# Attention over 2048 tokens in two halves, q, k and gate products by seven block products, shared expert and routing inside the same loop, and a gather that skips empty slots

**Trace summary.** The page is one execution under the profiler, slowest core; times in us unless marked ns, Lnnn a source line. Parts: engine busy times, 40 slices in busy tenths (PEclk is TensorE's granted clock), DMA queues, the critical chain, the costliest instruction groups (busy, mean ns, idle before and its releaser), DMA issues. The chain is left out here.

```text
span 2804.6 us, 38618 instructions
## 1 busy us (share of the span) xinstructions
PE 2684.2 (96%) x14446; PEld 2285.2 (81%) x14446; DVE 1172.1 (42%) x2075; ACT 961.6 (34%) x1822; POOL 623.5 (22%) x542
## 2 busy tenths in 40 slices
PE   6999999999999999999999999999999978859999
PEld 4888888888888888888888888888887667747777
DVE  5333333333333333333333333333365557645553
ACT  3233333333333333333333323333332147623332
POOL 3021211112121212121211212121211557631110
PEclk9999999999999999999999999999999999979999
DMA  5000101010000000000101010000000169931100
GB/s 202 1 14 30 43 0 43 0 43 7 36 7 36 7 36 7 36 21 22 43 0 43 0 43 7 36 7 36 27 1 20 48 214 327 299 112 31 46 31 30
DMA packets 44319, 139.53 MB, mean 50 GB/s; under 512 B 7393, under 2 KB 11233, under 8 KB 42098
## 3 DMA queue, kind: packets, MB, share of 16 engines
q1 hardware_dynamic: 35602, 114.14, 11.3%
q0 software_dynamic: 8672, 24.79, 3.3%
HBM read 114.25 MB, written 24.78 MB: 50 GB/s over the span
## 5 line engine op out<-in xcount | busy, mean ns | idle before, releaser
L225 PE MATMUL proj<-xh,wh 128*128 128x512 f32 x1568 | 637.4, 407 | 1.2 <-PEq L104 1.2
L227 PE MATMUL proj<-xh,wl 128*128 128x512 f32 x1568 | 615.8, 393 | 0.0
L226 PE MATMUL proj<-xl,wh 128*128 128x512 f32 x1568 | 610.9, 390 | 0.0
L681 POOL TENSOR_TENSOR sqacc<-sqacc,sq 128x512 f32<-128x512 f32 x128 | 165.5, 1293 | 926.0 <-ACT sq L556 923.6
L227 PEld LDWEIGHTS proj<-xh,wl 128*128 128x128 f32 x1568 | 294.5, 188 | 66.9
L630 DVE TENSOR_TENSOR vl<-vt,vh 128x256 fp32r<-128x256 f32 x128 | 54.4, 425 | 692.8 <-ACT vh L547 692.7
L226 PEld LDWEIGHTS proj<-xl,wh 128*128 128x128 f32 x1568 | 295.9, 189 | 55.1
L225 PEld LDWEIGHTS proj<-xh,wh 128*128 128x128 f32 x1568 | 295.4, 188 | 53.8 <-issue 1.3
L226 PE MATMUL proj<-wl,xh 128*128 128x256 f32 x1024 | 289.8, 283 | 0.0
L227 PE MATMUL proj<-wh,xl 128*128 128x256 f32 x1024 | 289.7, 283 | 0.0
L225 PE MATMUL proj<-wh,xh 128*128 128x256 f32 x1024 | 289.4, 283 | 0.0
(11 more groups left out here) (308 smaller groups left out, 4613.4 us busy)
## 6 DMA issues: line engine op xcount, KB each, us to landing
wraw<-in_w_pairs_dram SPq DMA_DIRECT2D x16, 2048.0 KB, 7.7
eraw<-in_ex_dram SPq DMA_DIRECT2D x31, 513.0 KB, 7.0
y_slots<-ey SPq DMA_DIRECT2D x31, 512.0 KB, 6.4
eraw<-in_ex_dram SPq DMA_DIRECT2D x31, 256.0 KB, 6.7
wraw<-in_o_pairs_dram SPq DMA_DIRECT2D x15, 512.0 KB, 3.2
draw<-in_decay_dram SPq DMA_DIRECT2D x16, 384.0 KB, 8.1
l_raw<-in_l_w_dram SPq DMA_DIRECT2D x28, 192.0 KB, 6.1
acc<-in_x_dram SPq DMA_DIRECT2D x16, 256.0 KB, 4.9
```

The source lines that it names most:

```text
L225: pe.matmul(out, wh, mh, start=start and i == 0, stop=False)
L226: pe.matmul(out, wh, ml, start=False, stop=False)
L227: ins = pe.matmul(out, wl, mh, start=False, stop=stop and i == n - 1)
L681: pool.tensor_tensor(sqacc[:, c], sqacc[:, c], sq[:], ALU.add).then_inc(p_sq, 1)
```

**Timings so far.**

| what | value |
|---|---|
| time, median of 3 runs | 2811.45 us (2809.99 to 2811.62) |
| the profiled execution's own time | 2806.5 us |
| span of the profile | 2804.6 us |
| TensorE matmul busy | 2684.2 us (96%) |
| VectorE, ScalarE, GpSimd busy | 1172.1, 961.6, 623.5 us |
| mean granted TensorE clock | 0.984 |
| DMA moved | 139.53 MB |

**Computes.**

```python
xn = layernorm(x)
q, k, v = silu(xn @ qkv_w.T) by head          # 512 -> 32 heads x 3 x 128
attn    = decayed causal attention(q, k, v)    # no softmax, decay table by head
normed  = norm_w * attn * rsqrt(mean(attn**2) + eps)
y       = sigmoid(xn @ gate_w.T) * normed @ out_w.T
idx     = two best experts by softmax(xn @ router_w + b) + bias, in the two best groups
z       = sum over idx of score * (silu(xn@w1+b1) * (xn@w2+b2) @ w3 + b3)   # and the shared expert
x       = x + y + z
```

**Modification.** The function with the loop over pairs and the blocks before and after it are replaced by one, `attention`, which runs its whole loop twice, for 1024 tokens each time. The 512 features and the 1024 tokens of a product for q, k, gate or the shared expert are cut in two: a 2 x 2 by 2 x 2 block product, which before took eight block products and now takes seven, of sums and differences of blocks (`FACTORS`). The sums of weights are formed by GpSimd, those of tokens by VectorE, those of results by ScalarE copies and VectorE additions; three PSUM banks instead of two hold projections. A pair's weights are loaded, combined and split once in each half. The values product is now made in plain float32 instead of three passes for the rows that had them. The shared expert is the 17th round of each half, the routing's choice stands in the first round of the second half, and between the halves the first half's result goes to DRAM and the other 1024 tokens are transposed anew. The gather of the routed experts gets a bounds check, and empty slots carry an index beyond it; its buffers are cleared once.

```diff
-                three_passes(pe, pj[j % 2][:], parts, True, True).then_inc(pe_proj, 1)
-                three_passes(pe, ot[h][:, b * S:(b + 1) * S], [(vh[:, b, c], vl[:, b, c], mh[i % 2][:], ml[i % 2][:])],
-                             True, False)
-                pe.matmul(ot[h][:, b * S + P:(b + 1) * S], vt[:, 2 * b + 1, c], ms[i % 2][:, S:MC],
-                          start=False, stop=True).then_inc(pe_av, 1)
...
+A11, A12, S1, A22, S3, S2, S4 = range(7)
+B11, B12, B21, B22, T1, T2, T3, T4 = range(8)
+FACTORS = {1: (A11, B11), 2: (A12, B21), 3: (S4, B22), 4: (A22, T4), 5: (S1, T1), 6: (S2, T2), 7: (S3, T3)}
+BANK = {1: 0, 2: 0, 5: 2, 3: 2, 6: 1, 7: 1, 4: 1}
+ORDER = (1, 5, 6, 2, 7, 3, 4)
+WBLK = 2 * P
+WSEC = 7 * WBLK
+V_AT = 3 * WSEC
+WALL = V_AT + 2 * SEC
+RAW = 2 * SEC
+TMP = 3 * WBLK
+HT = T // 2
+HTILES = HT // P
+UNITS = NP_
+PASSES = 7 * 3 + 4
+TAKES = 6 * 3 + 4
+SPLITS = 16
+FILL = {0: 4, 1: 8, "o": 10, 2: 14, "v": 16}
...
+    def add_up(pool, r, done, n):
+        blk = [r[:, i * WBLK:(i + 1) * WBLK] for i in range(4)]
+        sums = [tmp[:, i * WBLK:(i + 1) * WBLK] for i in range(3)]
+        pool.tensor_tensor(sums[0], blk[0], blk[2], ALU.subtract).then_inc(done, 1)
+        pool.wait_ge(done, n + 1)
+        pool.tensor_tensor(blk[2], blk[2], blk[3], ALU.add).then_inc(done, 1)
+        pool.wait_ge(done, n + 2)
+        pool.tensor_tensor(sums[1], blk[2], blk[0], ALU.subtract).then_inc(done, 1)
+        pool.wait_ge(done, n + 3)
+        pool.tensor_tensor(sums[2], blk[1], sums[1], ALU.subtract).then_inc(done, 1)
...
+        def sums(self, v, k):
+            b = [self.bank(k, i)[:] for i in range(4)]
+            st = [staged[:, i, :] for i in range(4)]
+            v.wait_ge(x_a_copy, 2 * self.m + k + 1)
+            v.tensor_tensor(st[0], st[2], b[B11], ALU.subtract).then_inc(x_v_st, 1)
+            v.tensor_tensor(st[2], b[B22], st[2], ALU.subtract).then_inc(x_v_st, 1)
+            v.wait_ge(x_v_st, 8 * self.m + 4 * k + 1)
+            v.tensor_tensor(st[1], b[B22], st[0], ALU.subtract).then_inc(x_v_st, 1)
+            v.wait_ge(x_v_st, 8 * self.m + 4 * k + 3)
+            v.tensor_tensor(st[3], b[B21], st[1], ALU.subtract).then_inc(x_v_st, 1)
...
+            def all_rounds(eng, run):
+                run(0)
+                with eng.Fori(1, UNITS - 1) as n:
+                    run(n)
+                run(UNITS - 1)
+                run(UNITS)
...
+                    def product(n, j, k):
+                        if k == 1:
+                            if not zero(n):
+                                wait(pe, w_lo, split_at(n - 1, j))
+                                if j == 0:
+                                    wait(pe, a_c, taken_at(n - 1, "v", 0))
+                            elif j == 2:
+                                wait(pe, w_lo, 4)
+                            if j:
+                                wait(pe, a_c, taken_at(n, "a", j - 1))
+                        if k == 5:
+                            if j:
+                                wait(pe, a_c, taken_at(n, "c", j - 1))
+                            elif not zero(n):
+                                wait(pe, a_c, taken_at(n - 1, "v", 3))
+                        if k == 6:
+                            wait(pe, a_c, taken_at(n, "ab", j))
+                        if k == 7:
+                            wait(pe, v_c, summed_at(n, j, "c"))
+                        if k == 4:
+                            wait(pe, v_c, summed_at(n, j, "e"))
+                        a, b = FACTORS[k]
+                        parts = []
+                        for c in range(2):
+                            m = slice(j * WSEC + a * WBLK + c * P, j * WSEC + a * WBLK + (c + 1) * P)
+                            parts.append((wh[:, m], wl[:, m], xh[:, b, c, :], xl(b)[:, c, :]))
+                        three_passes(pe, pj[BANK[k]][:], parts, k in (1, 5), True).then_inc(pe_p, 1)
...
+                    def values(u, g):
+                        if g == 0:
+                            wait(pe, a_c, taken_at(u, "v", 3))
+                        else:
+                            wait(pe, a_sq, 4 * u + g)
+                        for i in (2 * g, 2 * g + 1):
+                            hd, b = ITEMS[i]
+                            c, out = slice(hd * DH, (hd + 1) * DH), ot[:, (b % 2) * S:(b % 2 + 1) * S]
+                            wait(pe, v_mask, 8 * u + i + 1)
+                            pe.matmul(out, vt[:, 2 * b, c], ms[i % 2][:, 0:S], start=True, stop=False,
+                                      skip_group_check=True)
+                            ins = pe.matmul(out[:, P:S], vt[:, 2 * b + 1, c], ms[i % 2][:, S:MC], start=False, stop=True,
+                                            skip_group_check=True)
+                        ins.then_inc(pe_av, 1)
...
+                    def section(n, j, *ks):
+                        for k in ks:
+                            product(n, j, k)
+                    def run(n):
+                        if zero(n):
+                            for j in range(3):
+                                section(n, j, *ORDER)
+                            if last:
+                                masks = router.lg.rearrange("p t e -> p (t e)")
+                                wait(pe, v_masks, 1)
+                                pe.matmul(ot[:, 0:NT * E], consts[:, C_TRI:C_TRI + P], masks, start=True, stop=True)
+                                pe.matmul(op[0][:, 0:NT * E], consts[:, C_ONES:C_ONES + P], masks, start=True,
+                                          stop=True).then_inc(pe_pre, 1)
+                        else:
+                            u = n - 1
+                            section(n, 0, 1, 5)
+                            values(u, 0)
+                            scores(u, 2)
+                            scores(u, 3)
+                            section(n, 0, 6, 2, 7)
+                            values(u, 1)
+                            scores(u, 4)
+                            scores(u, 5)
+                            section(n, 0, 3, 4)
+                            section(n, 1, 1)
+                            values(u, 2)
+                            scores(u, 6)
+                            scores(u, 7)
+                            section(n, 1, 5)
+                            project_out(u, 0)
+                            section(n, 1, 6)
+                            project_out(u, 1)
+                            project_out(u, 2)
+                            section(n, 1, 2)
+                            project_out(u, 3)
+                            section(n, 1, 7)
+                            values(u, 3)
+                            section(n, 1, 3, 4)
+                            if isinstance(n, int) and n == UNITS:
+                                for t in range(TPG, HTILES):
+                                    project_out(u, t)
+                                return
+                            section(n, 2, 1, 5)
+                            for t, k in zip(range(TPG, HTILES), (6, 2, 7, 3)):
+                                project_out(u, t)
+                                section(n, 2, k)
+                            section(n, 2, 4)
+                        for i in range(3):
+                            project_v(n, i)
+                        scores(n, 0)
+                        scores(n, 1)
+                        project_v(n, 3)
+                    pe.matmul(pj[1][:], wh[:, 0:P], xh[:, 0, 0, :], start=True, stop=True)
+                    all_rounds(pe, run)
...
+                        wait(pe, a_c, taken_at(UNITS, "c", 1))
+                        wait(pe, v_sh, 4)
+                        wait(pe, dma_rows, 16 * HTILES)
+                        for i in range(4):
+                            refill.transpose(pe, 0, i)
+                        for t in range(TPG):
+                            shared_out(t)
+                        for i in range(4):
+                            refill.transpose(pe, 1, i)
+                        for t in range(TPG, HTILES):
+                            shared_out(t)
+                        for t in range(2):
+                            refill.route(pe, t, sc[1])
+                        refill.by_token(pe, ot)
...
+                    def summed(n, j, what):
+                        if what == "c":
+                            wait(v, pe_p, product_at(n, j, 6))
+                            wait(v, a_c, taken_at(n, "t5", j))
+                            v.tensor_tensor(pj[2][:], pj[1][:], t5[:], ALU.add).then_inc(v_c, 1)
+                        else:
+                            wait(v, pe_p, product_at(n, j, 7))
+                            v.tensor_tensor(t5[:], pj[1][:], t5[:], ALU.add).then_inc(v_c, 1)
...
-                                        bass.IndirectOffsetOnAxis(ap=cur[n][:, s:s + 1], axis=0)).then_inc(dma_x[n], 16)
+                                        bass.IndirectOffsetOnAxis(ap=cur[n][:, s:s + 1], axis=0),
```

(179 more changed lines are left out.)

1363 lines of the change are left out of this document (828 added, 535 removed).

**Effect.** Change in run time: -2.7%.

The kernel after takes 2734.7 us, median of four runs (2732.76 to 2736.24), beside 2810.72 us for the kernel before on the same chip: ratio 0.9729, 95% interval 0.9712 to 0.9746. It is 2.7% faster.

What follows compares the result with a forecast made beforehand. TensorE was taken to bound the attention. From 2811 us, less 103 (rounds), 5 (shared expert) and 18 (routed experts), plus 28, 11 and 15 of new costs, came about 2739 us; predicted 2738 us, range 2700 to 2785.

Steps and rivals of the forecast that it cites:

- 126 us of gain: Whole kernel: 103 us off the 32 attention rounds, 5 off the shared expert, 18 off the routed experts.
- 54 us of new cost: Whole kernel: 28 us for the second half's beginning, 11 for the first block, 15 for small costs in the rounds.
- Values in plain float32: Attention rounds: a values item costs 0.66 us like a score product, so eight items cost about 0.9 us more.
- The round: Two heads and 1024 tokens: passes saved less dearer values, net 3.2 us for each of 32 rounds, 103 us in all.
- the 4.1 us for the passes: Projections of a round: from 144 passes to 126, which takes away 18 passes of 0.23 us.
- Routed experts: Routed experts' stage: DMA queues bound it, nearly half the slots are empty, so skipping their gather takes 18 us off.
- Steady stalls: Attention rounds: doubled weight splits, additions releasing PSUM banks and half-busy GpSimd cost under 1 us a round, 15 us in all.
- The strongest way to the other side: Attention rounds: three-bank waits cost 5 us a round, not 0.5; 144 us more, about 2880 us; slower had chance 0.08.
- 39 us of gaps: New TensorE gaps: 28 us where the second half begins and 11 us in the first block.
- a term of 11 us: First block: TensorE stays idle longer, since sums and splits must be ready; 11 us.
- a term of 28 us: Second half's beginning: drain, refill of transposed blocks, block boundary; some 40 VectorE additions of 0.69 us in a row, 28 us.

**Why the prediction came out right.**

The forecast was 2738 us and the time is 2734.7 us. The direction and the mechanism were right: TensorE bounds the attention, and a product taken from its stream is paid in full. The closeness is in part luck, since two sums were each about 25 us too small and stood on opposite sides: 126 us of gain and 54 us of new cost were forecast, 151 us and 80 us were found. The 151 are 125 us of the 32 rounds, 20.3 us of the routed experts and 5.5 us of the shared expert, which no run measured by itself. Without layer one the profile's span fell by 70.8 us, and that leaves 80 us of new cost.

**The main cause.** Seven products in place of eight take 18 passes of 0.23 us from each of 32 rounds (a round is two heads over 1024 tokens). With one product issued twice, so that eight stood in the stream again, the kernel took 2863.1 us, 128.4 us more than with seven and 1.8% slower than the kernel before. A round went from 61.74 to 65.87 us. With eight products all the rest of the change would lose time.

**Values in plain float32: right in the new order of products, too dear in the old one.** The forecast took a values item to cost what a score item costs when another plain product follows, 0.66 us instead of 0.545, 0.9 us a round and 28 us in all. In the kernel before, this part of the change alone cost 18.3 us (2831.0 against 2812.7): a fast pass followed each pair of values items there, and the pair ended 0.08 us sooner. In the kernel after, scores follow three of the four pairs of a round, and there two items take the 1.31 us that was forecast.

**The round: 3.9 us less, not 3.2; the 4.1 us for the passes was mis-sized.** With the distances between TensorE's starts added up over one steady round (844.39 to 975.67 us before, halved, and 760.73 to 822.47 after), its passes of 512 columns took 44.9 us before and 40.1 us after, 4.8 us less and not 4.1, and all other products took 20.8 and 21.6 us, the 0.9 us more that were forecast. The forecast counted only the 18 passes that went. Of the 0.7 us beyond them some 0.3 us come from a change in order: a pass of 512 columns that stands first behind plain products starts its successor after 0.31 us instead of 0.23, and that happens four times a round instead of eight. Another 0.3 us lie in the 48 passes of the output projection, which start 0.227 us apart instead of 0.233. Why they stand closer is open. So the new order, with the plain products drawn together, does not make a round shorter by itself: what it saves at the first passes it loses among the plain products, where the scores behind a pair of values items start after 0.22 us, and a fast pass in their place started after 0.14.

**Routed experts: right.** 18 us were forecast for the rows that are no longer gathered, the stage lost 20.3 us, and gathering all slots again cost 24.2 us. The forecast's reason, that the DMA queues bound the stage, holds in part: their share fell from 0.86 to 0.80 over the stage, and TensorE's waits for gathered rows, from the second tile on, from 31.3 to 13.9 us.

**Steady stalls: forecast 15 us, found none.** This term stood for waits on copies and additions that release PSUM banks, and for the doubled splits. In 28 of 32 rounds TensorE is busy throughout, although five of the seven products wait for such a copy or addition and GpSimd's busy time rose from 623.5 to 1351.1 us. Nor did a wait hide under the busy row: 18 passes put back into a round made it 4.13 us longer, which is their full price. The strongest way to the other side, 5 us of such waits a round, did not come; such waits exist only in the first round of each half, where no attention stands between the projections.

**Seam, fills, start and end: 39 us of gaps were forecast, and TensorE's idle time there grew by 65.** This is the larger miss, and its parts missed differently:

- The first block had a term of 11 us, as TensorE would stand idle longer before the first sums and splits are ready. Its idle time there went from 24.2 to 37.2 us, 13.0 more. The block grew by only 3.5 us, since 9.5 us of TensorE's work in it (25.4 against 15.9 us) moved to the seam with the transposes and routing of 1024 tokens.
- The seam had a term of 28 us, for a drain, a refill and a block boundary. TensorE stands idle for 23.9 us between the halves and for 11.3 us in the first round of the second half, 35.2 us together. The reason given for the term, a row of VectorE operations, holds in part: 36 operations of 128x512 stand there between 1077.1 and 1117.5 us, and the two longest gaps of TensorE, 10.9 and 8.3 us, end when VectorE releases an output bank. But with the same operations in another order the idle time between the halves fell from 23.9 to 10.3 us, so their order counted for more than their number.
- The first round of the first half was in no term: 8.4 us idle, 0.7 before.
- The end of the attention was in no term either: 24.7 us idle, 15.8 before. GpSimd starts 32 indirect stores, 41 us in a row, only when its last round is over, and TensorE waits 18.6 us for the first gathered rows, where it waited 8.2 before. With the stores issued in the last two rounds that wait fell to 10.8 us; the time fell by 6 to 8 us, with overlapping intervals.

That makes 13.0 + 35.2 + 7.7 + 8.9 = 64.8 us. The other 15 of the 80 us are no idle time: between the first projection and the experts TensorE's busy time fell by 105.7 us, where 125 us of the rounds and 5.5 of the shared expert, less the 9.5 us of work that moved in, would make 121.

**The clock, left out of the forecast.** After the 10.9 us gap in the seam the passes start 0.43 us apart instead of 0.23, at 1.2 GHz instead of 2.4 by the granted clock (0.50 there), for about ten passes; the half's last stretch has a granted clock of 0.90. With two of VectorE's scalings and additions per group of four moved ahead of its sums, so that TensorE got its banks sooner, the clock in that stretch was 1.00, TensorE's busy time for the same instructions fell by 3.6 us, its idle time by 13.5 us, and the kernel took 2720.7 us, 14 us less. The Trainium skill says as much in "TensorE: Matmul & The Clock Gate", Part 1: an idle array goes back to 1.2 GHz, and products of 512 columns then start 426.7 ns apart; the trace agrees (0.43 us). For the full clock the same part has 215.7 ns, and here the measurement decides: passes of fp32r started 227 to 233 ns apart.

What TensorE's slow clock took in the fills and at the end (granted clock 0.96, 0.91 and 0.86 there) was not isolated. So some 11 of the 15 us stay without a shown cause. Layer one was 3.1 us shorter in the profile after, at a granted clock of 0.98 instead of 0.96, but its code is the same; over the other runs of either kernel it took between 304.7 and 307.8 us, so this is not put down to the change.

**What to carry to other kernels.**

Where TensorE's stream is the bound and shows no idle time, passes taken from it are paid one for one, and sums and splits on half-idle engines cost nothing, as here, until an engine's order of work, more than its load, delays a release. Splitting a loop in two costs a fill, a drain and a seam each time: count the work that stands in a row there on the engines that release TensorE's buffers, count what an engine does only after its last round, and put releases ahead of preparation. A price taken from a timeline holds for the neighbours that it was read between.

**What the runs showed of the hardware.**

- A plain float32 product of 128 columns holds up a following plain product for 0.22 us and a following fp32r pass for 0.14 us, and the first fp32r pass behind plain work takes 0.31 us to its successor instead of 0.23.
- Passes of 512 columns start 0.227 us apart in some stretches and 0.23 to 0.234 in others, at a granted clock of 1.00 in both. The output projection's 24 passes in a row, behind passes of 256 columns, took 0.233 us each in the kernel before; in blocks of 6 and 12 among the block products they took 0.227 us. What decides it is open.
- With the rows of empty slots skipped by the gather's bounds check, 7.85 MB less, not only the stage became shorter (by 20 us): the weights' and the results' own transfers landed in 4.5 and 3.8 us instead of 7.0 and 6.4. With all slots gathered again they took 6.4 and 6.3 us.
- An indirect store of 128 four-byte rows occupied GpSimd for 0.96 us, with 0.30 us between two, so 32 of them were 41 us.
